# Gating the mixer output on GpSimd instead of VectorE, with the output projection one slot earlier

## The diff under test

The three instructions of `mixer_out` move from VectorE (slot 1) to GpSimd, where they stand ahead of the next chunk's first unit, and behind the last chunk's last unit. There they wait for the gate, and for the last projection to have read `yg`. TensorE's table has the output projection in slots 1 and 2 instead of 2 and 3.

```diff
-PE_AT = dict(turn1=0, in_x=1, out_proj=(2, 3), in_z=4, delta=(5, 6, 7, 8), turn2=7, gate=8, turn_gate=9,
+PE_AT = dict(turn1=0, in_x=1, out_proj=(1, 2), in_z=4, delta=(5, 6, 7, 8), turn2=7, gate=8, turn_gate=9,
...
-DVE_AT = dict(mixer_out=1, conv=3, conv_gate=4, residual=4, stats2=4, quantise=(5, 6), z_gate=6, route_groups=9,
+DVE_AT = dict(conv=3, conv_gate=4, residual=4, stats2=4, quantise=(5, 6), z_gate=6, route_groups=9,
...
-            def mixer_out(c, par):
-
-                dve.wait_ge(s_y_added, (c + 1) * NU)
-
-                v.tensor_tensor(yb[:], ya[par][:, CH:CH + HALF], ya[par][:, CH + HALF:], ALU.add)\
-                    .then_inc(s_yb_ready, 1)
-                v.tensor_tensor(yg[:, A], ya[par][:, A], zs[par][:, A], ALU.mult).then_inc(s_yg_ready, 1)
-                dve.wait_ge(s_yb_ready, c + 1)
-                v.tensor_tensor(yg[:, B], yb[:], zs[par][:, B], ALU.mult).then_inc(s_yg_ready, 1)
...
-                if post and slot == DVE_AT["mixer_out"]:
-                    mixer_out(i - 1, 1 - par)
...
-            mixer_out(c, 1)
             residual(c)
...
+            def mixer_out(c, par):
+
+                wait(pool, s_y_added, (c + 1) * NU)
+                pool.wait_ge(s_zs_ready, c + 1)
+                wait(pool, s_po_done, c)
+                g.tensor_tensor(yb[:], ya[par][:, CH:CH + HALF], ya[par][:, CH + HALF:], ALU.add)\
+                    .then_inc(s_yb_ready, 1)
+                g.tensor_tensor(yg[:, A], ya[par][:, A], zs[par][:, A], ALU.mult).then_inc(s_yg_ready, 1)
+                pool.wait_ge(s_yb_ready, c + 1)
+                g.tensor_tensor(yg[:, B], yb[:], zs[par][:, B], ALU.mult).then_inc(s_yg_ready, 1)
...
             def body(i, par, post=True, pre=True):
+                if post:
+                    mixer_out(i - 1, 1 - par)
                 for u in range(NU):
                     times_c(i, u)
                     add_y(i, par, u)
...
+            mixer_out(n_chunks - 1, 1)
             inv_std(n_chunks - 1, 1)
```

## What the kernel has to compute

```python
h = A_bar * h + dt[:, :, None] * b_t[:, None, :] * x_t[:, :, None]
y_t = jnp.sum(h * c_t[:, None, :], axis=-1)          # N = 16 states
...
y = y + x_conv * D_param[None, None, :]
y = y * jax.nn.silu(z)
return jnp.einsum('bld,ed->ble', y, out_w) + out_b
...
h = h + attn(layernorm(h))
h = h + ffn(layernorm(h))       # gate, top-2 routing, experts
```

## Where the time went without the edit

| what | value |
|---|---|
| time, median of 3 | 913.84 us (911.87 to 914.1) |
| the profiled execution | 913.72 us, span 911.9 us |
| VectorE busy | 686.8 us (75%) |
| GpSimd busy | 663.9 us (73%) |
| TensorE busy | 627.7 us (69%) |
| ScalarE busy | 444.4 us (49%) |
| GpSimd, products `hc` (192) | 263.7 us busy, 136.4 us idle before them, 132.0 us of it for VectorE's scan |
| GpSimd, additions `ya` (192) | 247.1 us busy |
| VectorE, scans `hs` (192) | 234.4 us busy |
| first half of an output projection on TensorE | from 567.56 to 569.65 us |

### Profiler output for the unedited kernel

How to read it: one execution, slowest core, us unless ns; L and a number is a source line. 1 busy time by engine, 2 the same in 40 slices (tenths; PEclk the granted TensorE clock), 3 DMA queues, 4 the chain that set the end, 5 groups by cost and what they waited for, 6 DMA issues and landing times.

```text
span 911.9 us, 10546 instructions
## 1 busy us (share of the span) xinstructions
PE 627.7 (69%) x2788; PEld 324.9 (36%) x2788; DVE 686.8 (75%) x1013; ACT 444.4 (49%) x679; POOL 663.9 (73%) x547
## 2 busy tenths in 40 slices
PE   1456413586958895879768695869587964596487
PEld 1113101233623353325533353335333542153245
DVE  4326997488798787968898888987996888888143
ACT  3465664474646364645456464647364542432111
POOL 0107779886998599878988698869986998889212
PEclk9655755577976598668976797679865995589589
DMA  9122232122522161124322252123221412232021
GB/s 341 55 72 104 71 139 69 69 69 85 185 86 70 69 219 68 70 71 175 125 87 70 89 176 88 69 105 128 71 83 38 162 70 86 69 140 76 0 70 41
DMA packets 40625, 89.62 MB, mean 98 GB/s; under 512 B 5088, under 2 KB 26208, under 8 KB 39296
## 3 DMA queue, kind: packets, MB, share of 16 engines
q1 hardware_dynamic: 40576, 89.13, 28.4%
HBM read 85.57 MB, written 3.54 MB: 98 GB/s over the span
## 4 chain that ended last, share of the span: by engine, by line
issue 31%; PE 27%; POOL 21%; DVE 14%; ACT 4%; DMA 1%; POOLq 1%; DVEq 1%; SPq 0%; ACTq 0%
POOL hc L1424 9%; POOL ya L1433 7%; PE pf L507 6%; PE pf L678 6%; PE pg L507 5%; POOL work L1444 2%; PE pf L616 2%; PE pf L615 2%; DVE stats L1023 2%; DVE pb L1091 2%; POOL h0b L1414 1%; DVE hs L1099 1%; PE pb L598 1%; PE pf L550 1%; POOL xl L1407 1%
## 5 line engine op out<-in xcount | busy, mean ns | idle before, releaser
L1424 POOL TENSOR_TENSOR hc<-hs,cg 128x512 f32<-128x512 f32 x192 | 263.7, 1373 | 136.4 <-DVE hs L1099 132.0
L1099 DVE TENSOR_TENSOR_SCAN hs<-decay,pb 128x512 f32<-128x512 f32 x192 | 234.4, 1221 | 45.1 <-ACT decay L880 18.5
L1433 POOL TENSOR_TENSOR ya<-ya,hc 128x512 f32<-128x512 f32 x192 | 247.1, 1287 | 15.5 <-POOL hc L1424 0.7
L598 PE MATMUL pb<-bc,sel 96*128 96x512 bf16 x128 | 62.7, 490 | 115.5 <-DVE hs L1099 111.4
L678 PE MATMUL pf<-w,work 128*128 128x192 f32 x576 | 120.3, 356 | 24.0 <-POOL work L1444 21.3
L678 PEld LDWEIGHTS pf<-w,work 128*128 128x128 f32 x576 | 100.9, 203 | 49.3 <-POOL work L1444 41.3
L1444 POOL TENSOR_TENSOR work<-work,cwg 128x512 f32<-128x512 f32 x64 | 81.2, 1269 | 37.0 <-DVE work L1187 18.7
L1091 DVE TENSOR_TENSOR pb<-pb,ut 128x512 f32<-128x512 f32 x128 | 87.8, 686 | 20.5 <-PE pb L598 15.5
L880 ACT ACTIVATE decay<-dt,a_neg 128x504 f32<-128x504 f32 x128 | 89.4, 706 | 21.9 <-DVE hs L1099 19.0
L781 ACT ACTIVATE xn<-h,shift,rstd 128x192 f32<-128x192 f32 x68 | 31.6, 537 | 101.6 <-POOL shift L1401 101.6
L507 PE MATMUL pf<-x_parts,w_hi 128*128 128x512 f16 x240 | 73.4, 419 | 1.1 <-DVE work L1187 0.7
(11 more groups left out here) (177 smaller groups left out, 1134.2 us busy)
## 6 DMA issues: line engine op xcount, KB each, us to landing
cg<-c_home SPq DMA_DIRECT2D x64, 512.0 KB, 3.5
cg<-c_home SPq DMA_DIRECT2D x128, 128.0 KB, 3.7
cwg<-cw_home SPq DMA_DIRECT2D x32, 512.0 KB, 4.1
xs<-in_x_dram SPq DMA_DIRECT2D x8, 1536.0 KB, 7.7
out_dram<-h SPq DMA_DIRECT2D x8, 384.0 KB, 2.5
work<-in_w_dram SPq DMA_DIRECT2D x2, 1152.0 KB, 11.4
w<-in_w_dram SPq DMA_DIRECT2D x1, 864.0 KB, 14.2
cg<-in_tok_w_dram SPq DMA_DIRECT2D x1, 576.0 KB, 4.0
```

Of the source, the lines that this page charges most:

```text
L598: last = mm(dst[:], sel[:, n, :], bc[par][:, :], start=True, stop=True)
L1099: v.tensor_tensor_scan(hs[u % H_RING], decay[u % A_RING], b[:], 0.0, ALU.mult, ALU.add).then_inc(s_h_ready, 1)
L1424: g.tensor_tensor(hc[u % Y_RING], hs[u % H_RING], cg[slot][:, j, :], ALU.mult).then_inc(s_hc_ready, 1)
L1433: g.tensor_tensor(dst, dst, hc[u % Y_RING], ALU.add).then_inc(s_y_added, 1)
```

## A guess before measuring

GpSimd and VectorE together were taken to bound each chunk's first slots. The terms -3 + 0.5 + 1.3 gave about -1 us; with some gain from a freer VectorE later in the chunk, 912 us was predicted, range 906 to 919.

## Timing with the edit

Change in run time: +1.1%.

The changed kernel takes 923.16 us (920.37 to 925.43) against 913.79 us: some 9.4 us slower. Estimated from the single executions, the ratio is 1.0106, with a 95% interval of 1.0091 to 1.0122.

A forecast was written before the change was run, and what follows sets the result against it.

The forecast's parts named there:

- unit 3 taken up on VectorE near 665.4 instead of 666.5: At a chunk boundary inside the loop body: unit 3 starts earlier, 1 us gained at each of three boundaries.
- gated values at 662.7: At a boundary inside the loop body: GpSimd's gated values ready near 662.7, when the projection's first half was to follow.
- 2.1 us for half a projection: On TensorE at a boundary inside the body: the projection's first half, ahead of unit 3's spread, takes 2.1 us.
- the gating's length: On GpSimd, per chunk: the three moved instructions take an estimated 2.7 us.
- the gating fits into GpSimd's gaps: Up to the second norm: 2.7 us of new work fills 2.7 us of idling; norm starts within half a microsecond.
- the bare gating at the end: At the program's end: gating takes 2.7 us on GpSimd for 1.4 us on VectorE, a loss of 1.3 us.
- the loop's edges: Four boundaries where the loop starts or returns: between nothing and 0.4 us of loss.
- The three boundaries inside the body: Chunk boundaries inside the loop body: 1 us gained at each, -3 in the sum.
- The rival that I named: Late spread holds back states, GpSimd's gaps stay unfilled: 2.7 us less 1 us at seven boundaries, 927 us; slower 0.23.

## Afterwards

### Why the prediction was wrong

I predicted 912 us (906 to 919), faster or unchanged; it was 923.16 us, slower by some 1%. The main cause is the order of work on TensorE. With the output projection one slot earlier, its first half stands ahead of the spread (the matmul that lays a row of B over the partitions) for unit 3 of the next chunk's scan, and VectorE, which needs that spread, stops. With the gating on GpSimd as in the change and the projection alone put back, the kernel took 910.15 us: the projection's place costs 13.0 us.

- **The two halves of the change, apart.** Gating on GpSimd alone, projection in its old slots: 910.15 us against 913.53 us for the kernel before, run beside it, a gain of 0.4%. Projection in the new slots alone, gating left on VectorE: 927.24 us, a loss of 1.5%. Both: 923.16 us. The slots cost 13.7 us with the gating on VectorE and 13.0 us with it on GpSimd, so the cause doesn't hang on who gates. Moving the projection's first half alone gave 920.63 us, 10.5 of the 13.0 us.
- **The step that failed: unit 3 taken up on VectorE near 665.4 instead of 666.5, a gain of 1 us.** The sum for it was gated values at 662.7 plus 2.1 us for half a projection, counted at a boundary between chunks inside the loop body. It had the gating's length right (2.63 us, measured). Two terms were wrong. First, the gating isn't the last thing that the half projection waits for: TensorE takes its work in order, and the input projection of the chunk after stands in front, itself held 1.18 us by ScalarE's copy. In the changed kernel, at the boundary between the fourth and the fifth chunk, the values are ready at 473.17 and the projection begins at 474.53. Second, the half took 3.75 us (474.53 to 478.28), not 2.1. I had taken the 2.1 us from another boundary, at which TensorE ran at its higher clock. So unit 3's scan came 2.0 us later than before, counted from unit 0's, where I had it 1 us earlier; VectorE idled 5.87 us for it. With the old slots it idled 2.12 us at this boundary, and the 3.75 us between the two are the half projection.
- **Both terms stood in the trace of before,** at the very boundary of the sum (L598 is the spread, L615 and L616 are the projection):

```profile
664.07 0.61 PE L598 MATMUL pb<-bc,sel 96*128 96x512 bf16 x1
664.64 1.01 PE L615 MATMUL pf<-out_w,yg 128*128 128x192 f32 x2
...
668.39 0.61 PE L598 MATMUL pb<-bc,sel 96*128 96x512 bf16 x1
```

  The spread for unit 3 follows the input projection at 664.07, so a half projection put there can't start earlier, and the half took 3.75 us here too (664.64 to 668.39). With the 0.64 us from the spread's start to VectorE (478.28 to 478.92), that gives unit 3 near 668.5 instead of 666.5: the 2.0 us of loss that were measured.
- **The clock of TensorE.** In the 15 us behind unit 0's scan at the boundary between the fourth and the fifth chunk, the mean granted clock was 0.78 before, and 0.50, the lower of its two levels, in the changed kernel and also in the one with the gating on GpSimd and the old slots. In the kernel before it rose during the input projection; why it didn't rise there in the others isn't shown. The windows are those three, in that order (us, then busy us and instructions of PE, PEld, DVE, ACT, POOL, granted clock, DMA share, GB/s):

```profile
461.85:476.85 15.00, 12.60 (x72) 6.30 (x70) 14.46 (x16) 7.19 (x12) 13.56 (x11) 0.78 0.33 103
```

```profile
467.40:482.40 15.00, 13.82 (x53) 7.04 (x51) 8.15 (x10) 5.97 (x10) 14.35 (x13) 0.50 0.25 85
```

```profile
460.28:475.28 15.00, 13.82 (x53) 7.09 (x51) 11.69 (x14) 8.81 (x14) 14.53 (x14) 0.50 0.23 85
```

  New and old slots give TensorE the same 53 instructions and the same 13.82 us at the same clock; only the order differs, and VectorE gets 8.15 us of work done in one and 11.69 us in the other. Over whole executions the clock doesn't part them either: at 0.748 and 0.747 the new and the old slots took 920.37 and 909.74 us. Nor does the loss at a boundary hang on it: between the sixth and the seventh chunk half a projection took 3.75 us before and after the change, and unit 3 still came 2.0 us later.
- **The gain of 3.4 us is less sure than the loss.** The kernel before took 910.5 us at a mean clock of 0.752 and 914.61 us at 0.731, and the kernel with the old slots ran at 0.753 on average, against 0.740. At like clocks the two lie 0.75 us apart (910.5 at 0.752, 909.75 at 0.753) or 2.2 us (913.14 at 0.742, 910.95 at 0.741). How much of the gain is VectorE's freed time isn't shown.
- **Right only with the old slots: the gating fits into GpSimd's gaps.** I counted 2.7 us of gaps up to the second norm and 2.7 us of work. With the projection in its old slots GpSimd runs without a gap up to that norm at the boundaries inside the body, and a second 2.7 us of multiplications per chunk made that kernel 20.8 us slower, nearly eight times 2.7. In the changed kernel, between the fourth and the fifth chunk, GpSimd idles 2.56 us up to the norm all the same, waiting for VectorE, and the norm comes 2.0 us later, where I had it within half a microsecond.
- **Right: the bare gating at the end**, 1.3 us; measured 2.76 - 1.45 = 1.31 us.
- **Wrong too: the loop's edges.** For the four boundaries at the loop's edges I had between nothing and 0.4 us of loss. From unit 0's scan to the second norm they came out 3.6, 2.0, 0.3 and 0.6 us longer, in order of time, 6.5 us in all; unit 3's spread waits for the half projection there as well. The three boundaries inside the body came out 2.0 us longer each, 6.1 us in all, where I had 3 us of gain.
- **The rival that I named** had the late spread hold back GpSimd's states, for 927 us. That held, and its 12 us for seven boundaries is near the 12.6 us measured up to the norm. The price was luck, though: it was GpSimd's 2.7 us less 1 us for VectorE, and not the half projection.
- **Where the harm ends up.** At the seven boundaries the stretch from unit 0's scan to unit 3's is 12.9 us longer in all than before. With 1.3 us at the end that makes 14.2 us; the two executions that were traced lie 11.7 us apart (925.43 and 913.72), so 2.5 us came back later in the chunks. With the old slots the stretch is 12.9 us shorter in all than before, and only 3.4 us are won. At a boundary inside the body unit 3 comes 1.7 us earlier then and the norm only 0.7 us, with GpSimd busy all the way.

### What to carry to other kernels

When a consumer is moved forward on an in-order engine, look at what it is moved in front of, and at who waits for that: here half a projection of 2.1 to 3.75 us went ahead of a spread of 0.4 to 0.6 us that VectorE needed. Split a change of two parts before judging it, since here one part lost 13 us and the other, alone, was 3.4 us faster than the kernel before. And read a TensorE term off the trace at the place that the sum is about, not at another, where the clock can differ.

### What the runs showed of the hardware

VectorE's three gating instructions took 1.48, 1.75 and 1.48 us beside a busy GpSimd, and 0.43, 0.68 and 0.42 us alone at the end of the program; GpSimd does the same work in 0.72, 1.27 and 0.72 us. So beside each other's work the engine that is slower by itself did the three faster, in 2.63 us against 4.5 us. GpSimd's own product was stretched too, to 1.72 us from 1.26 us, while VectorE gated. The timeline of the kernel before, VectorE and then GpSimd:

```profile
661.43 1.75 DVE L1108 TENSOR_TENSOR yg<-ya,zs 128x512 f32<-128x512 f32 x1
```

```profile
662.60 1.72 POOL L1424 TENSOR_TENSOR hc<-hs,cg 128x512 f32<-128x512 f32 x1
```

The Trainium skill, SBUF — State Buffer, section "SBUF: two separate sides", says that the two engines share a port pair as an exclusive lock, held for a whole instruction, and that VectorE instructions with two SBUF inputs contend for it with GpSimd instructions that read SBUF; the trace agrees, 1.48 us against 0.43 us for the same 256 columns.

That the order of instructions alone can make a wait is the other point: at one boundary, with the gating on GpSimd, TensorE had the same 53 instructions and 13.82 us of work at the same clock with the projection in its old and its new slots, and VectorE's wait for one spread grew from 2.12 to 5.87 us. The Trainium skill, TensorE: Matmul & The Clock Gate, section "Step-by-step: what each phase is for", says that matmuls stay in program order and only weight loads are pulled ahead; the trace agrees, the spread at 478.28 us following the projection whose values it doesn't need.
